# State-space layer: steps, sums, B and C and the token tables in one stage instead of two

## The edit

One stage takes the place of two. The weights of B and C are loaded at its start. TensorE projects dt of the first sequence, the first part of B and C, dt of the second sequence, and then two more parts; both dt projections use one PSUM tile, which later holds the last rows of the sums. VectorE and ScalarE take the convolutions of the first two parts between operations of the softplus chain, and the chunk products of the first sequence are taken before the packed tile is transposed. SyncE issues the 24 stores of sums and decays and then the four of the tables, with edec before xdec.

```diff
-def mamba_setup_stage(nc, x_sb, x_keep, xT, packed, rows_d, wdt_d, per_head_d):
...
-def mamba_tables_stage(nc, xT, packed, tabs_d, cT, bnat, gm, conv, wbc_d, conv_d, consts_d, ident):
...
+def mamba_front_stage(nc, x_sb, x_keep, xT, packed, rows_d, cT, bnat, gm, conv, ap, ident):
...
-        dt_ps = [mem.ps(f"dt_ps{b}", [B * SH, S]) for b in range(B)]
+        dt_ps = mem.ps("dt_ps", [P, S])
+        lbank = dt_ps
...
-                sp.dma_start(wdt_in[:, :, :], wdt_d).then_inc(consts_in, 16)
-                sp.dma_start(head[:, :], per_head_d).then_inc(consts_in, 16)
+                sp.dma_start(wdt_in[:, :, :], wdt_d).then_inc(wdt_in_done, 16)
+                sp.dma_start(head[:, :], per_head_d).then_inc(wdt_in_done, 16)
+                sp.dma_start(wbc_in[:, :, :, :], wbc_d).then_inc(loaded, 16)
+                sp.dma_start(conv[:, :, :], conv_d).then_inc(loaded, 16)
+                sp.dma_start(consts[:, :, :], consts_d.rearrange("p (a c) -> p a c", a=2)).then_inc(loaded, 16)
                 sp.dma_start(x_keep.rearrange("(i p) d -> p i d", p=P), x_sb[:, :, :]).then_inc(kept, 16)
                 sp.wait_ge(sums_copied, B)
                 for g in range(SG):
...
                         p0 = b * SH + g * GH
                         sp.dma_start(eac_d[g, b * QT:(b + 1) * QT].rearrange("i q f l -> (q f) i l"),
                                      e[p0:p0 + GH, :].rearrange("h (i l) -> h i l", l=P)).then_inc(sums_out, 16)
+                ready = ((pk_copied, 2 * (NT // CB)), (pk_copied, 2 * (NT // CB)), (edec_done, 1), (xdec_done, 1))
+                for k, (signal, count) in zip((0, 1, 3, 2), ready):
+                    sp.wait_ge(signal, count)
+                    sp.dma_start(tabs_d[:, :, k * P:(k + 1) * P].rearrange("g p n -> p g n"), tables[k][:, :, :]).then_inc(tabs_out, 16)
                 sp.wait_ge(sums_out, (B + 1) * SG * 16)
-
+                sp.wait_ge(tabs_out, len(tables) * 16)
...
+                def project_dt():
+                    pe.wait_ge(wdt_split, 1)
+                    todo = [(w, x, k) for k in range(DK) for w, x in split_products((wdt, xT))]
+                    for b in range(B):
+                        if b:
+                            pe.wait_ge(shifted, b)
+                        for c in range(S // BANK):
+                            t0 = b * S + c * BANK
+                            for n, (w, x, k) in enumerate(todo):
+                                last = nc.tensor.matmul(dt_ps[:, c * BANK:(c + 1) * BANK], w[:, k, :], x[:, k, t0:t0 + BANK],
+                                                        start=(n == 0), stop=(n == len(todo) - 1))
+                        last.then_inc(dt_done, 1)
+                        if b == 0:
+                            project(0)
+
                 def project(n):
                     s, m = parts[n]
+                    pe.wait_ge(split, 1)
...
+                project_dt()
+                project(1)
+                project(2)
+                chunk_products(0)
+                chunk_products(1)
+                project(3)
+                pe.wait_ge(sums_copied, B)
+                pe.wait_ge(dt_copied, B)
+                pe.wait_ge(g_masked, 2)
+                pe.wait_ge(n_copied, 2)
+                for b in range(NT // CB):
+                    if b >= 2:
+                        pe.wait_ge(pk_copied, 2 * (b - 1))
+                    for j in range(CB):
+                        i = b * CB + j
+                        last = nc.tensor.transpose(tbank[b % 2][:, j * P:(j + 1) * P], packed[:, i * P:(i + 1) * P], ident[:, :])
+                    last.then_inc(pk_done, 1)
+                pe.wait_ge(pk_copied, 2 * (NT // CB))
+                flat = sums[:, :, :].rearrange("p g n -> p (g n)")
+                for c in range(SG * NT * GH // BANK):
+                    last = nc.tensor.matmul(lbank[:, c * BANK:(c + 1) * BANK], last_row, flat[:, c * BANK:(c + 1) * BANK],
+                                            start=True, stop=True)
+                last.then_inc(last_done, 1)
+                chunk_products(2)
+                chunk_products(3)
...
+                def copy_rows(b):
+                    act.wait_ge(n_done, b + 1)
+                    nc.scalar.activation(bnat[:, b * CB:(b + 1) * CB, :], tbank[1][:, :].rearrange("p (j n) -> p j n", j=CB),
+                                         ACT.Copy, scale=0.25).then_inc(n_copied, 1)
+
+                act.wait_ge(wdt_in_done, 32)
+                nc.scalar.activation(wdt[0][:, :, :], wdt_in[:, :, :], ACT.Copy).then_inc(wdt_rounded, 1)
                 act.wait_ge(loaded, 48)
                 nc.scalar.activation(wbc[0][:, :, :, :], wbc_in[:, :, :, :], ACT.Copy).then_inc(rounded, 1)
+                nc.scalar.activation(neg_a[:, :], head[:, 0:1], ACT.Exp).then_inc(a_done, 1)
                 tap_now(0)
+                act.wait_ge(shifted, B)
+                nc.scalar.activation(e[:, :], z[:, :], ACT.Abs).then_inc(abs_done, 1)
+                act.wait_ge(abs_done, 1)
+                nc.scalar.activation(e[:, :], e[:, :], ACT.Exp, scale=-1.0).then_inc(exp_done, 1)
                 tap_now(1)
+                act.wait_ge(u_done, 1)
+                nc.scalar.activation(l[:, :], u[:, :], ACT.Ln).then_inc(ln_done, 1)
+                tanh(0)
+                tanh(1)
+                act.wait_ge(steps_done, 1)
+                for b in range(B):
+                    nc.scalar.activation(packed[SH:2 * SH, tokens[b]], z[of[b], :], ACT.Copy).then_inc(dt_copied, 1)
+                tap_now(2)
+                copy_rows(0)
+                copy_rows(1)
+                act.wait_ge(sums_done, QT)
+                nc.scalar.activation(packed[0:SH, tokens[1]], u[of[1], :], ACT.Copy).then_inc(sums_copied, 1)
+                nc.scalar.activation(e[:, :], u[:, :], ACT.Exp).then_inc(eac_done, 1)
+                tap_now(3)
                 for b in range(NT // CB):
                     act.wait_ge(pk_done, b + 1)
                     for k, (dst, scale) in enumerate(((sums, 1.0), (steps, 0.5))):
                         src = tbank[b % 2][:, :].rearrange("p (i k g h) -> p i k g h", i=CB, k=2, g=SG)[:, :, k, :, :]
                         out = dst[:, :, b * CB * GH:(b + 1) * CB * GH].rearrange("p g (i h) -> p i g h", i=CB)
                         nc.scalar.activation(out, src, ACT.Copy, scale=scale).then_inc(pk_copied, 1)
-                tanh(0)
-                tanh(1)
-                tap_now(2)
-                tap_now(3)
-                act.wait_ge(pk_copied, 2 * (NT // CB))
+                tanh(2)
                 act.wait_ge(min_done, 1)
                 nc.scalar.activation(gap[:, :, :], gap[:, :, :], ACT.Exp).then_inc(wdec_done, 1)
-                tanh(2)
+                nc.scalar.activation(edec[:, :, :].rearrange("p g n -> p (g n)"), lbank[:, :], ACT.Exp).then_inc(edec_done, 1)
                 tanh(3)
-                nc.scalar.activation(edec[:, :, :].rearrange("p g n -> p (g n)"), lbank[:, :], ACT.Exp).then_inc(edec_done, 1)
-                for b in range(NT // CB):
-                    act.wait_ge(n_done, b + 1)
-                    nc.scalar.activation(bnat[:, b * CB:(b + 1) * CB, :], tbank[1][:, :].rearrange("p (j n) -> p j n", j=CB),
-                                         ACT.Copy, scale=0.25).then_inc(n_copied, 1)
+                copy_rows(2)
+                copy_rows(3)
...
+                def mask_products(b):
+                    dve.wait_ge(g_done, b + 1)
+                    v.tensor_tensor(gm[:, b * CB:(b + 1) * CB, :], tbank[0][:, :].rearrange("p (j c) -> p j c", j=CB),
+                                    causal.unsqueeze(1).broadcast_to([P, CB, P]), ALU.mult).then_inc(g_masked, 1)
+
+                dve.wait_ge(wdt_rounded, 1)
+                v.tensor_tensor(wdt[1][:, :, :], wdt_in[:, :, :], wdt[0][:, :, :], ALU.subtract).then_inc(wdt_split, 1)
                 dve.wait_ge(rounded, 1)
                 v.tensor_tensor(wbc[1][:, :, :, :], wbc_in[:, :, :, :], wbc[0][:, :, :, :], ALU.subtract).then_inc(split, 1)
+                for b in range(B):
+                    dve.wait_ge(dt_done, b + 1)
+                    v.tensor_scalar(z[of[b], :], dt_ps[of[b], :], head[of[b], 1:2], None, ALU.add).then_inc(shifted, 1)
                 convolve(0)
+                dve.wait_ge(exp_done, 1)
+                link(v.tensor_scalar(u[:, :], e[:, :], 1.0, None, ALU.add))
+                v.tensor_scalar(u[:, :], u[:, :], 1.0, None, ALU.max).then_inc(u_done, 1)
                 convolve(1)
+                dve.wait_ge(ln_done, 1)
+                link(v.tensor_tensor(l[:, :], l[:, :], e[:, :], ALU.mult))
+                link(v.tensor_scalar(u[:, :], u[:, :], 1.0, 1e-30, ALU.subtract, ALU.max))
+                link(v.scalar_tensor_tensor(e[:, :], u[:, :], 1e-30, e[:, :], ALU.is_equal, ALU.mult))
+                link(v.reciprocal(u[:, :], u[:, :]))
+                link(v.tensor_tensor(l[:, :], l[:, :], u[:, :], ALU.mult))
```

(122 more changed lines are left out.)

## The computation

```python
proj = input_states @ in_proj_w.T
gate, hBC, dt = jnp.split(proj, [INTER, INTER + CONV_DIM], axis=-1)
x = conv_general_dilated(hBC.transpose(0, 2, 1), conv_w, ...)      # 4 causal taps per channel
hBC = silu((x + conv_b[None, :, None]).transpose(0, 2, 1))
hs, Bmat, Cmat = jnp.split(hBC, [INTER, INTER + G_ * N_], axis=-1)  # B, C: 128 channels each
dt = softplus(dt + dt_bias)
Adt = -jnp.exp(A_log)[None, None, :] * dt
A_cum = jnp.cumsum(Ac, axis=-1)                # within a chunk; the kernel takes chunks of 128
Gm = jnp.einsum('bclhn,bcshn->bclsh', Cc, Bc)  # C times B per chunk, masked to s <= l
...                                            # the loop over heads and chunks, gate, norm, out projection
```

## Baseline

| | |
|---|---|
| time before, median of 3 | 3579.52 us (3578.13 to 3589.37) |
| profiled execution | 3578.34 us, span 3576.5 us |
| TensorE busy, share of the span | 2952.2 us, 83% |
| VectorE | 2157.2 us, 60% |
| ScalarE | 1590.6 us, 44% |
| GpSimd | 1436.8 us, 40% |
| setup stage, 1599.7 to 1652.0: TensorE / VectorE / ScalarE busy | 8.49 / 22.52 / 11.85 us of 52.30, granted clock 0.57 |
| tables stage, 1652.0 to 1700.3: the same | 26.79 / 26.23 / 16.12 us of 48.30, granted clock 0.71 |

### Profiler output for the unedited kernel

The page is one execution under the profiler, slowest core; times in us unless marked ns, Lnnn a source line. Parts: engine busy times, 40 slices in busy tenths (PEclk is TensorE's granted clock), DMA queues, the critical chain, the costliest instruction groups (busy, mean ns, idle before and its releaser), DMA issues. The chain is left out here.

```text
span 3576.5 us, 50214 instructions
## 1 busy us (share of the span) xinstructions
PE 2952.2 (83%) x16336; PEld 2312.9 (65%) x16336; DVE 2157.2 (60%) x3738; ACT 1590.6 (44%) x3214; POOL 1436.8 (40%) x1294
## 2 busy tenths in 40 slices
PE   5899998999998279923599999999999828888898
PEld 4666676676676279922477777777777615555787
DVE  5655655556655257635488888888888582222232
ACT  2434444434433034402367777777777512222221
POOL 2644655555544300030166666666666521111000
PEclk9999999999999589956699999999999958888999
DMA  1000000000000232221133333233232200000000
GB/s 72 1 1 1 16 1 2 15 1 1 7 1 1 107 127 98 88 79 41 59 106 107 96 106 114 86 113 111 92 107 95 92 33 1 6 6 6 0 0 24
DMA packets 122608, 180.64 MB, mean 51 GB/s; under 512 B 11108, under 2 KB 95076, under 8 KB 119528
## 3 DMA queue, kind: packets, MB, share of 16 engines
q1 hardware_dynamic: 119272, 168.99, 14.3%
q0 software_dynamic: 3072, 8.39, 0.7%
HBM read 155.33 MB, written 22.02 MB: 50 GB/s over the span
## 5 line engine op out<-in xcount | busy, mean ns | idle before, releaser
L653 POOL TENSOR_TENSOR attn_probs<-attn_probs,attn_rinv 128x1024 f32<-128x1024 f32 (+6 forms) x256 | 355.7, 1396 | 345.4 <-DVE attn_rinv L503 336.2
L581 ACT ACTIVATE attn_probs<-attn_score,attn_nmax 128x1024 f32<-128x1024 f32 (+6 forms) x256 | 213.5, 834 | 241.9 <-DVE attn_nmax L498 239.7
L388 PE MATMUL attn_bank<-attn_pT,attn_V 128*128 128x512 f32 (+3 forms) x832 | 318.7, 535 | 0.9 <-ACT attn_pT L458 0.9
L645 POOL TENSOR_TENSOR attn_rs<-attn_raw,attn_rope 64x512 f32<-64x512 f32 x160 | 238.7, 1492 | 196.8 <-ACT attn_raw L558 190.5
L407 PE MATMUL attn_score<-attn_kT,attn_qT 128*128 128x512 f32 (+3 forms) x1248 | 308.5, 377 | 6.5 <-ACT attn_probs L581 6.5
L1723 ACT ACTIVATE ssm_decay<-ssm_decay,ssm_tab 128x128 f32<-128x128 f32 x1024 | 312.5, 393 | 0.0
L1782 DVE SCALAR_TENSOR_TENSOR ssm_cv<-ssm_xbank,mamba_conv,ssm_cv 128x1021 f32<-128x1021 f32 (+2 forms) x192 | 245.5, 1279 | 92.3 <-ACT ssm_cv L1698 92.0
L417 PE MATMUL attn_tbank<-main_ident,attn_probs 128*128 128x128 f32 x1376 | 202.7, 280 | 76.5 <-DVE attn_pT L456 58.8
L388 PEld LDWEIGHTS attn_bank<-attn_pT,attn_V 128*128 128x128 f32 x832 | 160.1, 197 | 151.2 <-issue 131.0
L1640 PE MATMUL ssm_ybank<-ssm_wout,ssm_yg 128*128 128x256 f32 x1024 | 245.9, 384 | 3.9 <-issue 3.9
L407 PEld LDWEIGHTS attn_score<-attn_kT,attn_qT 128*128 128x128 f32 x1248 | 217.4, 191 | 42.0 <-issue 6.1
(11 more groups left out here) (271 smaller groups left out, 6449.3 us busy)
## 6 DMA issues: line engine op xcount, KB each, us to landing
ssm_decay<-sums_rows SPq DMA_DIRECT2D x128, 512.0 KB, 3.7
ssm_eacb<-decay_rows SPq DMA_DIRECT2D x224, 128.0 KB, 3.1
ffn_w_in<-moe_w_dram SPq DMA_DIRECT2D x16, 1024.0 KB, 6.1
moe_in<-disp_zeros SPq DMA_DIRECT2D x4, 1280.0 KB, 8.5
ffn_rows<-moe_in SPq DMA_DIRECT2D x8, 640.0 KB, 7.2
moe_out<-ffn_result SPq DMA_DIRECT2D x8, 640.0 KB, 6.5
ssm_wx_in<-ssm_wx_dram SPq DMA_DIRECT2D x8, 512.0 KB, 5.4
ssm_wg_in<-ssm_wg_dram SPq DMA_DIRECT2D x8, 512.0 KB, 4.7
```

The lines of the kernel that those rows point to most:

```text
L388: last = nc.tensor.matmul(out[:, q0:], V[b][:, j, :], pT[c][:, j, q0:], start=(j == 0), stop=(j == nb - 1))
L581: nc.scalar.activation(probs[u % NP][:, 0:keys_of(i)], score[u % 2][:, 0:keys_of(i)], ACT.Exp, bias=nmax[:, u % NP:u % NP + 1], scale=1.0, ...
L645: nc.gpsimd.tensor_tensor(rs[i][lo:lo + DH // 2, :], raw[i][half, :], rope[half, table, c * BANK:(c + 1) * BANK], ALU.mult).then_inc(sin_d ...
L653: nc.gpsimd.tensor_tensor(row, row, rinv[:, u % NP:u % NP + 1].broadcast_to([P, keys_of(i)]), ALU.mult)\
```

## Timing with the edit

The edit saved 0.75% of the run time.

The changed kernel takes 3553.86 us (median of 4 runs, 3551.52 to 3558.23) against 3578.82 in the runs of before beside it: 25.0 us less, ratio 0.9925 with a 95% interval of 0.9904 to 0.9947.

The account below looks back on a forecast made before the run. No engine was taken as full: two stages of waits were the bound. Summed along VectorE, packing moves from 1637.4 to about 1643 and the end from 1700 to 1679.5, 20 us gained: 3559.5 us, range 3551 to 3570.

Parts of the forecast that it names:

- Two chains of waits, and stores between them: From about 1600 to 1700 us no engine is full; two stages wait in chains, the second until 24 stores land.
- Little work is removed: Across both stages, the change mostly moves loads, projections, convolutions and stores; it takes little work away.
- Two convolutions push the packing from 1637.4 to about 1643: Among the steps: the added wait for the second dt projection and 7.74 us of convolutions, less waits filled, delay packing's end.
- The stores stay just inside: End of the stage: stores issued from about 1655 need 12 us, four tables some 6 more, ending just before the work.
- The end at 1679.5: End of the joined stage, after the last chunk products: 1679.5 instead of 1700, a gain of 20 us.
- sums packed by VectorE: End of VectorE's packing of the running sums, put at about 1643 instead of 1637.4.
- two rounds of products, to ScalarE's second row copy: After packing: the first two rounds of chunk products with masks and copies, partly beside a convolution, done by 1654.
- ScalarE: pack, exponential, tap 3: After the early products: ScalarE packs the sums, takes their exponential and the fourth part's convolution tap, to 1659.
- eight table copies: After ScalarE's packing: eight copies for the tables, run beside the last convolution, to 1663.5.
- gap and its exponentials: After the table copies: last row, gap and exponentials, to 1669.
- finish 3: Near the stage's end: tanh and the finish of the last convolution, to 1672.
- end of the products: Last two rounds of chunk products, at about 3.7 us a round as before, ending at 1679.5.

## Review

### Why the prediction was right

The time fell inside the range of 3551 to 3570, 25.0 us less than before (3553.86) where 20 were predicted (3559.5), and the mechanism forecast is the one that the runs show. Two of its steps missed, the end of the work and the place of the last store, as told below. The main cause of the measured gain is that no store and no load stands between the steps and the work on B and C any more: with one stage and TensorE, VectorE and ScalarE taking their work in the old order, the front of the state-space layer took 82.59 us instead of 100.35, which is 17.8 of the 26.3 us that the changed kernel saves there. Of these, loading and rounding the weights early gave 4.4 by itself (95.97 us with two stages kept), and the 13.4 beyond it come from the 24 stores, and the end of a stage behind them, no longer standing ahead of the work: from the first store to the first projection it was 14.09 us with two stages and 0.03 with one. The other 8.6 came with the new order of the work, most likely from the projections and convolutions among the steps.

- *Two chains of waits, and stores between them.* Right. The changed kernel that waited for its 24 stores again had a front 16.8 us longer, of which TensorE stood 12.36 us waiting for them.
- *Little work is removed.* Right: VectorE is busy 2157.2 us before and after, and TensorE has 16336 matmuls in both.
- *Two convolutions push the packing from 1637.4 to about 1643.* Right: it ends at 1643.12 in the trace after, whose front starts 0.96 us later than before's, so 1642.2 on the same clock. It waited for the second dt projection (VectorE idle 4.22 us), as forecast.
- *The stores stay just inside.* Missed by a little: SyncE's last wait, 4.9 us for the table `xdec`, ends at 1674.1, 0.3 us behind ScalarE's last row copy, which ends at 1673.81. With the start set equal the last store lands at 1673.2, where the sum put it too (1655, and 12 and 6 us); the work beside it ended earlier than forecast. The loop stage started 1.08 us behind the last row copy, against 0.58 in the kernel with the early products moved back to the end, whose tables had landed by then, so this cost some 0.5 us.
- *The end at 1679.5.* Missed: the end was put 6.6 us too late, which is why the gain came out larger than forecast. It is 1673.81, or 1672.85 with the start set equal. Set equal likewise, the steps of the prediction stand against the trace so:

| step | forecast | measured | lag of the forecast |
|---|---|---|---|
| sums packed by VectorE | 1643 | 1642.2 | 0.8 |
| two rounds of products, to ScalarE's second row copy | 1654 | 1651.5 | 2.5 |
| ScalarE: pack, exponential, tap 3 | 1659 | 1654.8 | 4.2 |
| eight table copies | 1663.5 | 1657.3 | 6.2 |
| gap and its exponentials | 1669 | 1663.4 | 5.6 |
| finish 3 | 1672 | 1665.6 | 6.4 |
| end of the products | 1679.5 | 1672.9 | 6.6 |

5.4 of the 6.6 us arise between the packed sums (1643) and the last of the table copies (1663.5), in two terms of the sum. The first is the early rounds: the products of a round take 2.05 us at the end of the tables stage before, and the second early round took 1.13, with TensorE at the higher of its two clocks (2.4 GHz), as it was for the projection and the packed transposes behind it. The second is ScalarE's part: three operations and eight copies were given 9.5 us (1654 to 1663.5) and took 5.9. The eight copies alone, given 4.5, took 2.6 (1655.68 to 1658.28), as they had before the change (1665.36 to 1667.97). The transposes were there in time, and the exponential of the sums needed no table load, since the tanh before it uses the same table. Before, that exponential came behind a logarithm and a load of 1.28 us. The Trainium skill, "ScalarE: Activation LUTs", section "Table sets: the hidden batching unit", lists exp and tanh in one table set, and this trace agrees: no load stands between the tanh at 1624.76 and the exponential at 1653.51.

```profile
1622.02 1.28 ACT L1254 ACT_TABLE_LOAD   x1
1623.31 1.06 ACT L1254 ACTIVATE front_th<-front_cv 128x1024 f32<-128x1024 f32 x1
...
1624.76 1.06 ACT L1254 ACTIVATE front_th<-front_cv 128x1024 f32<-128x1024 f32 x1 [0.40 <-DVE front_cv L1097]
...
1650.20 1.13 PE L1209 MATMUL front_tbank<-mamba_cT,front_bT 128*128 128x128 f32 x8 [1.83 <-DVE mamba_gm L1324]
...
1655.68 0.38 ACT L1291 ACTIVATE front_sums<-front_tbank 128x256 f32<-128x256 f32 x1
```

Busy times and the granted clock (the column PEclk, as a share of 2.4 GHz) of the first round, of the second, and of the first of the last two in the changed kernel:

```profile
core 0: us, PE busy (x) PEld busy (x) DVE busy (x) ACT busy (x) POOL busy (x), PEclk, DMA share, GB/s
1645.40:1647.50 2.10, 2.06 (x9) 2.06 (x10) 1.87 (x2) 0.16 (x1) 0.00 (x0) 0.50 0.00 0
1650.10:1651.80 1.70, 1.60 (x13) 1.63 (x14) 0.43 (x2) 0.00 (x0) 0.00 (x0) 1.00 0.00 0
...
1666.50:1668.60 2.10, 2.03 (x9) 2.03 (x10) 0.02 (x1) 0.00 (x0) 0.00 (x0) 0.50 1.02 294
```

The last two rounds, forecast at 3.7 us each, took 3.7 and 3.5 (products starting at 1666.57 and 1670.28): they began after 6.25 us in which TensorE was idle, at the lower clock, 1.2 GHz.

*What stays open.* Moving the early products back to the end shortened the front by 3.0 us in one profile (70.99 against 74.01), while the medians, 3552.81 and 3553.86, are too noisy to confirm it. The clock acts in it both ways: the products of its last two rounds took 1.13 us, those of the changed kernel 2.07 and 2.05, but its matmuls of the last rows took 3.78 us instead of 1.98. How the 8.6 us divide among the projections and convolutions among the steps, the new order at the end of the stage and the clock (in two profiles the same work up to the first store took 52.6 and 54.9 us) was not tried.

### What to carry to other kernels

Where a stage ends with stores that nothing in the next stage reads, the boundary costs their issue and landing plus the next stage's first load; joining the two stages took that back here with the order of TensorE, VectorE and ScalarE unchanged. Cost the boundary by the idle time on each side of it (here 19.6 us, from the end of VectorE's packing copy at 1637.43 to the next projection at 1657.04, of which 17.8 came back) before costing any finer interleaving. When work is moved between other work, look at what it then stands ahead of in the same engine's list: two copies of the rows of B, of the early products, held ScalarE's packing of the sums, and all 24 stores, by 6.6 us.

### What the runs showed that was not expected

- The same eight records of products took 1.05 to 1.16 us or 2.04 to 2.08, and the idle time just before them did not decide which: in the changed kernel the first round, after 22.71 us idle, took 2.08 and the second, 1.83 us after it, 1.13. In the changed kernel with a wait for the 24 stores added behind that point, the second round took 2.05 after the same 1.83 us. From one round to the next it was 3.7 us with products of 2.05 and 2.3 with 1.13, so a forecast of such a chain is uncertain by up to 1.4 us for each round.
- 24 small stores of 32 and 64 KB take 11.6 us of issue (5.37 and 6.23) and 13.5 us from the first issue to the last landing (1657.21 to 1670.69 in the kernel that waits for them), 1.0 MB or some 78 GB/s, and in SyncE's list every table stands behind them.
- In the changed kernel the tables then come in one burst: the issue of the last two took 1.40 and 1.46 us each, where those of before took 0.37 and 0.58. The last table landed 6.4 us after its issue began, where the last of before took 4.6, and so 0.3 us behind the last row copy.
